# Unread TensorE products in front of the first unit's logits and two waits of the loop, in a peridynamic-attention and FFN block on eight cores

## Chip, cores and metric

The kernel runs on all 8 cores of one Trainium2 chip, in two dies of four. Each core computes one sequence of 512 tokens by itself; nothing is exchanged. The time is the device time in microseconds of the slowest core, and the number to compare is the median of several runs. The profile shows one execution, on its slowest core (core 4) unless another is named.

## What is computed

One post-layernorm block on x of 8 x 512 x 256, all float32. Cut to what matters:

```python
disp = x @ W_disp.T            # 16 heads of 16 features
val  = x @ W_val.T
strain = disp_window - disp    # 64 earlier tokens of each token
fused  = strain @ strain_fused_w.T + strain_fused_b      # 32 features
bond   = gelu(fused[:16] + pos_feat) @ bond_out_w
damage = sigmoid(gelu(fused[16:]) @ damage_out_w + damage_out_b)
weights = softmax(bond - 10 * damage)                    # over the 64, causal
x = layernorm(x + (weights @ val_window) @ c_proj_w.T)
h = gelu(x @ ternary(W1).T + b1)
x = layernorm(x + h @ ternary(W2).T + b2)
```

## The kernel before

Tokens go in four blocks of 128 (TB). The window of 64 offsets is cut into 16 units of four offsets (UNITS, UW), so a core works through 64 units, g = 0 to 63; unit g belongs to block g // 16. Four units make a round r (GRP), whose logits gather in one PSUM bank, `lg_ps[r % 2]`.

A unit passes through four engines. VectorE subtracts nine of the 16 heads and GpSimd the other seven (`strain`, lines 623 and 564): the features of earlier tokens (`past`) minus those of the block's own tokens, which VectorE reads from the PSUM tensor `now_ps` and GpSimd from the SBUF copies `now0` and `now`. ScalarE applies the gelu in place (`gelu`, line 436). TensorE weighs the result into the logits bank (`unit_logits`, line 888) and counts `slot_used`. The ring between them has seven slots, and both subtracting engines run five units ahead (SLOTS, LEAD). GpSimd and VectorE wait for `slot_used` before they write a slot again.

When a round is complete, VectorE copies its bank to SBUF (`logits_out`, line 617, which counts `lg_evac` up by one for each round), TensorE turns it into `lt_ps` (`turn_logits`, line 902), ScalarE takes the tanh of one half, and VectorE combines both halves (`combine`, counting `logit_done`). `turn_logits(r)` waits for `lg_evac` of r + 1 and for `logit_done` of r, since `lt_ps` has to be read before it is written again.

Before each block of units, TensorE computes the block's own features into `now_ps` (`project_now(b)`, line 869). It may overwrite them only when VectorE has made its last strain of the block before, so it waits for `diff_dve` of 16 b; VectorE's first strain of the new block waits for `now_full`. `project_now(b)` stands in TensorE's program just ahead of unit 16 b - 6, that is unit 26 for b = 2. The values of the earlier tokens for blocks 1 to 3 come another way: TensorE makes `features(b)`, VectorE copies them (`features_out`, line 611, counting `feat_evac`), and the sync engine's queue writes them to DRAM and reads them back shifted into `past` and `now` (lines 405 to 412). The first such part leaves when features 0 and 1 are copied, and both strain engines wait for it before unit 16. A softmax (`maximum`, `less_maximum`, `exponentials`), a skewed trip of the weights through DRAM (`skewed`, `load_bands`), the turn of the bands, the product with the values, the projection, the layernorm and the feed-forward part follow for each block, between the units of later blocks.

The order of work on each engine is written out by hand. Every engine walks through the same numbered steps, four to a unit (BEAT); the tables `..._AT` say at which step each piece of other work stands. Each engine executes its own list in order and waits by semaphores. In a step the other work comes first and the unit last. Of weight here: `logits_out(r)` stands at step 16 (r + 1) + OUT_AT[r]. For r = 5 this is 96 + 12 = 108, and strain 31, the last of block 1, stands at the end of step 104. On TensorE `project_now(2)` stands in step 104 too. In step 108 VectorE has, in this order, the copy, a quarter of the ternary weights, `combine(4)` and strain 32. `turn_logits(4)` stands in step 80 of TensorE, `features(1)` and `displacement(2)` in step 16, `displacement(1)` in step 12. VectorE has the second copy of displacements in step 16 and the second copy of features in step 20, with strain 9 and `logits_out(0)` between.

The kernel already has unread products: eight at its start (line 1072), and 20 pairs in the tail (`keep_warm`, line 1062). Three places in the code matter:

```python
OUT_AT = (4, 4, 8, 8, 0, 12, 8, 12, 16, 12, 4, 0, -4, 40, 64, 76)
TURN_AT = (4, 20, 12, 16, 0, 20, 28, 24, 24, 20, 16, 12, 20, 48, 52, 56)
g % UNITS == UNITS - LEAD - 1 and g // UNITS + 1 < TB     # project_now of the next block
```

Of the kernel before, what the change touches and what calls it, by code (L numbers as in the profile page):

```python
# [12 lines left out]
P = 128  # L13
# [11 lines left out]
UNITS = W // UW  # L25
GRP = 4
# [15 lines left out]
LEAD = 5  # L42
# [30 lines left out]
BEAT = 4  # L73
FILL_AT = (296, 316, 328, 336, 344, 348, 360, 380, 384, 392, 404, 484, 512, 520, 540, 544, 548, 552, 556, 560)
FILL = 2
EARLY_ATTN_AT = (524,)
LATE_TURN_AT = (528, 584)
DISP_AT = (12, 16, 20)
# [21 lines left out]
def chunk_on_act(k):  # L100

    return k % 2 == 1
# [13 lines left out]
def post_ln_block(nc, xT, x_rows, dispT, strain_pack, diag_pack, small_pack, bias_rows, val_proj, w1T, w2T, out):  # L116
# [3 lines left out]
    with ExitStack() as ctx:  # L120
        def sb(name, *shape, dtype=F32):
            return ctx.enter_context(nc.sbuf_tensor(name, list(shape), dtype))

        def sem(name):
            return ctx.enter_context(nc.semaphore(name))
# [37 lines left out]
        ident = sb("ident", P, P)  # L163
        ones = sb("ones", P, P)
# [17 lines left out]
        def ps(name):  # L182
            return ctx.enter_context(nc.psum_tensor(name, [P, 512], F32))

        lg_ps = [ps("lg_ps0"), ps("lg_ps1")]
        lt_ps = ps("lt_ps")
# [6 lines left out]
        zeros_done, pool_made, ident_made = sem("zeros_done"), sem("pool_made"), sem("ident_made")  # L193
# [15 lines left out]
        lg_evac, lt_full = sem("lg_evac"), sem("lt_full")  # L209
# [16 lines left out]
        def wait(eng, s, n):  # L226

            if n > 0:
                eng.wait_ge(s, n)
# [9 lines left out]
        def listed(step, at):  # L239

            return [n for n in range(len(at)) if step == at[n]]
# [79 lines left out]
        def chunks_out(eng, n):  # L321

            on_act = sum(chunk_on_act(k) for k in range(n))
            wait(eng, chunk_act, on_act)
            wait(eng, chunk_dve, n - on_act)
# [275 lines left out]
        def _(dve):  # L601
# [94 lines left out]
            def band_turned(b, n):  # L696
                dve.wait_ge(pt_full, HG * b + n + 1)
                wait(dve, pv_done, HG * b + n - 1)
                nc.vector.tensor_copy(pt_sb[:, n % 2, :, :].rearrange("p h t -> p (h t)"),  # L699
                                      band_bank(b, n)).then_inc(pt_evac, 1)  # L700
# [11 lines left out]
            def early_attention():  # L712
                dve.wait_ge(pv_done, HG * TB - 1)
                attention_rows(TB - 1, weigh_bank(TB - 1, 0), slice(0, NH // 2 - 2), TB)
# [70 lines left out]
            for step in range(STEPS):  # L785
# [23 lines left out]
                for n in range(HG):  # L809
                    for b in due(step, COPY_AT[n]):  # L810
                        band_turned(b, n)
                for _ in listed(step, EARLY_ATTN_AT):
                    early_attention()
# [19 lines left out]
        def _(pe):  # L833
# [25 lines left out]
            def now_rows(hg, r, bank, b):  # L859

                rows = slice(QUAD * hg, QUAD * (hg + 1))
                return nc.tensor.matmul(paired(bank)[:, r, :, :], group_w[rows, r, :, :].rearrange("p o f -> p (o f)"),  # L862
                                        shift[rows, :, UW - 1 + b * P:UW - 1 + (b + 1) * P], start=True, stop=True)

            def now_bank(hg):

                return sum_ps[:] if hg == HG - 1 else now_ps[:, HPG * hg:HPG * (hg + 1), :].rearrange("p h t -> p (h t)")

            def project_now(b):
                pe.wait_ge(disp_evac, b + 1)  # L870

                wait(pe, diff_dve, UNITS * b)
                for r in range(PAIR):
                    for hg in range(HG if b == 0 else HG - 1):
                        ins = now_rows(hg, r, now_bank(hg), b)
                ins.then_inc(now_full, 1)
# [24 lines left out]

            def turn_logits(r):
                pe.wait_ge(lg_evac, r + 1)

                if r == 0:
                    pe.wait_ge(tern_step, 4)
                wait(pe, logit_done, r)
                for h in range(HPG):
                    to = lt_ps[:].rearrange("p (y a w j g) -> p a j g y w", y=2, a=PARTS, w=RW, j=2)
                    ins = nc.tensor.transpose(to[:, h // 2, h % 2, :, :, :],  # L910
                                              lg_sb[:, r % 2, h * P:(h + 1) * P], ident[:])
                ins.then_inc(lt_full, 1)
# [149 lines left out]
            def keep_warm(n):  # L1062

                if n == 0:
                    pe.wait_ge(lg_evac, ALL // GRP - 1)
                for _ in range(FILL):
                    nc.tensor.matmul(lg_ps[0][:, 0:P], ones[:], ident[:], start=True, stop=True)  # L1067
# [10 lines left out]
            pe.wait_ge(disp_evac, 1)  # L1078
            project_past()
            project_now(0)  # L1080
            pe.wait_ge(small_in, 16)
            chunks_out(pe, CHUNKS)
            for i in range(UW):
                ins = nc.tensor.matmul(lg_ps[0][FEAT * i:FEAT * (i + 1), 0:UNITS], ppw,
                                       rel.rearrange("p (u i) -> p i u", i=UW)[:, i, :], start=True, stop=True)
            ins.then_inc(pos_full, 1)
            pe.wait_ge(zeros_done, 3)
            pe.wait_ge(pool_made, 5)
            pe.wait_ge(ident_made, 1)
            for step in range(STEPS):  # L1090
                for _ in listed(step, TOTAL_AT):
                    ternary_sum()
# [6 lines left out]
                for r in rounds_due(step, TURN_AT):  # L1099
                    turn_logits(r)  # L1100
# [17 lines left out]
                if step in units:  # L1118
                    g = step // BEAT
                    if g % UNITS == UNITS - LEAD - 1 and g // UNITS + 1 < TB:  # L1120
                        project_now(g // UNITS + 1)
                    unit_logits(g)
# [55 lines left out]
```

## Time and profile before

| | |
|---|---|
| three runs, us | 202.0, 202.24, 202.7 (median 202.24) |
| the profiled execution, us | 201.89 |
| its spans by core, us | 197.8 to 200.1, core 4 the longest |
| mean granted TensorE clock by core | 0.931 to 0.946 |
| busy on core 4 | TensorE 86%, VectorE 77%, ScalarE 74%, GpSimd 69% |

The time of an execution is some 1.8 us more than the span of its slowest core; the sum of the prediction is made against 201.89. A row of a timeline gives start, duration in us, engine, line, operation, tiles and shape, how many instructions are merged, and in brackets the idle time before it with what ended it. A float32 product of TensorE makes two records, a transpose one. Durations of TensorE are modelled at their ends, so consecutive rows overlap by a little. PE is TensorE, PEld its weight loads, DVE VectorE, ACT ScalarE, POOL GpSimd. The granted clock is given as a share of 2.4 GHz.

### The profile page before, as it was taken

The numbers are of one execution on the slowest core, as the hardware profiler recorded it, in microseconds if no ns is written. First come the engines' busy times: TensorE is split into PE (matmuls) and PEld (weight loads), VectorE is DVE, ScalarE is ACT, GpSimd is POOL, SyncE is SP. The second block draws the span as 40 slices with busy tenths as digits, with TensorE's granted clock in tenths as the row PEclk, the third lists the DMA queues.
The fourth block names the chain that finished last, engine by engine and source line by source line (L and its number), as shares of the span: only waits on it lengthen the run. The fifth ranks groups of instructions, "written<-read, shape, count | busy, mean of one in ns | idle before, by whom it ended". The sixth has DMA issues, their size and how long they took to land.

```text
span 200.1 us, 3921 instructions; the slowest of 8 cores (197.8 to 200.1 us)
## 1 busy us (share of the span) xinstructions
PE 172.9 (86%) x1450; PEld 103.5 (52%) x1450; DVE 154.4 (77%) x215; ACT 149.1 (74%) x117; POOL 137.9 (69%) x97
## 2 busy tenths in 40 slices
PE   7829999869919919999889999997899999989991
PEld 7505654433411413444247545432683789878990
DVE  3399689899999999999999899889955595045302
ACT  2169999959899999999999999999899145200020
POOL 4779999389999999999999799949961000000101
PEclk9985699997975996999999999999999999999999
DMA  4997039839999181000000740000183003600000
GB/s 114 182 313 236 11 75 186 197 89 189 197 242 302 47 231 51 3 0 5 0 0 3 184 130 29 0 2 5 39 174 132 0 0 89 210 20 29 0 0 26
DMA packets 14787, 18.74 MB, mean 94 GB/s; under 512 B 1424, under 2 KB 11952, under 8 KB 14768
## 3 DMA queue, kind: packets, MB, share of 16 engines
q1 hardware_dynamic: 14336, 17.97, 36.4%
q10 hardware_dynamic: 432, 0.52, 0.9%
q8 instruction: 11, 0.18, 0.4%
q14 instruction: 8, 0.07, 0.1%
HBM read 12.98 MB, written 5.51 MB: 92 GB/s over the span
## 4 chain that ended last, share of the span: by engine, by line
PE 40%; DVE 29%; issue 14%; DMA 8%; SPq 4%; DVEq 1%; ACT 1%; POOL 1%; POOLq 0%; ACTq 0%
DVE ring L629 14%; PE lg_ps L896 14%; PE turn_ps L943 4%; PE sum_ps L1058 4%; DVE now_ps L679 3%; PE sum_ps L960 3%; DMA band<-band_scratch 3%; SPq L410 3%; DMA now<-features 2%; PE sum_ps L842 2%; PE now_ps L862 2%; PE lt_ps L1072 2%; DVE E_ L670 2%; DVE lg_sb L621 2%; PE turn_ps L854 1%
## 5 line engine op out<-in xcount | busy, mean ns | idle before, releaser
L573 POOL TENSOR_TENSOR ring<-past,now 128x896 f32<-128x896 f32 (+7 forms) x64 | 125.4, 1997 | 6.4 <-DMA now<-features 3.7
L442 ACT ACTIVATE ring<-ring,posb 128x2048 f32<-128x2048 f32 (+7 forms) x64 | 117.3, 1894 | 2.4 <-POOL ring L573 2.2
L629 DVE TENSOR_TENSOR ring<-past,now_ps 128x1152 f32<-128x1152 f32 (+7 forms) x64 | 79.8, 1277 | 2.6 <-PE now_ps L862 0.8
L896 PE MATMUL lg_ps<-ring,small 128*32 128x512 f32 (+14 forms) x512 | 67.3, 631 | 2.8 <-ACT ring L442 2.8
L583 POOL TENSOR_TENSOR rstd<-ve,minus_half 128x1 f32<-128x1 f32 x8 | 4.4, 551 | 49.2 <-DVE ve L752 49.2
L896 PEld LDWEIGHTS lg_ps<-ring,small 128*32 128x32 f32 x512 | 12.8, 115 | 25.2 <-issue 17.4
L910 PE MATMUL lt_ps<-ident,lg_sb 128*128 128x128 f32 x64 | 11.0, 297 | 7.2 <-DVE E_ L670 7.1
L910 PEld LDWEIGHTS lt_ps<-ident,lg_sb 128*128 128x128 f32 x64 | 7.3, 150 | 17.4 <-issue 16.8
L1058 PE MATMUL sum_ps<-w,hT 128*128 128x256 f32 x64 | 14.9, 381 | 0.0
L451 ACT ACTIVATE th<-lt_ps,half_bias 128x256 f32<-128x256 f32 x16 | 7.4, 464 | 9.9 <-PE lt_ps L910 9.8
L748 DVE BATCH_NORM_STATS2 stats<-sum_ps 128x6 f32<-128x256 f32 x8 | 3.4, 431 | 12.6 <-PE sum_ps L1058 11.3
L1058 PEld LDWEIGHTS sum_ps<-w,hT 128*128 128x128 f32 x64 | 11.9, 190 | 2.3 <-ACT hT L466 0.8
L699 DVE COPY pt_sb<-turn_ps 128x512 f32<-128x512 f32 x12 | 8.3, 689 | 4.1 <-PE turn_ps L943 4.0
L621 DVE COPY lg_sb<-lg_ps 128x512 f32<-128x512 f32 x16 | 11.0, 686 | 0.5 <-PE lg_ps L896 0.5
L1067 PE MATMUL lg_ps<-ident,ones 128*128 128x128 f32 x80 | 10.2, 276 | 0.0
L862 PE MATMUL now_ps<-shift,group_w 32*128 32x256 f32 x48 | 5.1, 435 | 5.7 <-DVE ring L629 5.7
L1067 PEld LDWEIGHTS lg_ps<-ident,ones 128*128 128x128 f32 x80 | 9.7, 192 | 0.3
L960 PEld LDWEIGHTS sum_ps<-V,pt_sb 128*64 128x64 f32 x192 | 6.4, 137 | 6.4 <-DVE pt_sb L699 4.2
L943 PEld LDWEIGHTS turn_ps<-ident,band 128*128 128x128 f32 x48 | 6.3, 194 | 6.4 <-issue 5.4
L699 DVE COPY pt_sb<-now_ps 128x512 f32<-128x512 f32 x4 | 2.7, 689 | 8.8 <-PE now_ps L943 8.5
L943 PE MATMUL turn_ps<-ident,band 128*128 128x128 f32 x48 | 8.4, 298 | 0.3
L477 ACT COPY oT_sb<-now_ps 128x128 f32<-128x128 f32 x1 | 0.3, 266 | 10.4 <-PE now_ps L971 10.4
(131 smaller groups left out, 222.5 us busy)
## 6 DMA issues: line engine op xcount, KB each, us to landing
band<-band_scratch SPq DMA_DIRECT2D x8, 512.0 KB, 5.3
past<-features SPq DMA_DIRECT2D x4, 512.0 KB, 10.6
band_scratch<-E_ SPq DMA_DIRECT2D x4, 512.0 KB, 13.0
band_scratch<-E_ SPq DMA_DIRECT2D x14, 128.0 KB, 2.4
w<-w1T SPq DMA_DIRECT2D x1, 1024.0 KB, 7.3
w<-w2T SPq DMA_DIRECT2D x1, 1024.0 KB, 12.1
past<-features SPq DMA_DIRECT2D x4, 256.0 KB, 6.5
now<-features SPq DMA_DIRECT2D x4, 224.0 KB, 10.9
```

The source lines that it names most:

```text
L442: nc.scalar.activation(v, v, ACT.Gelu, bias=posb[:, u:u + 1]).then_inc(gelu_done, 1)
L573: nc.gpsimd.tensor_tensor(to, before, at, ALU.subtract).then_inc(diff_pool, 1)
L621: nc.vector.tensor_copy(lg_sb[:, r % 2, :], lg_ps[r % 2][:]).then_inc(lg_evac, 1)
L629: nc.vector.tensor_tensor(to, before, at, ALU.subtract).then_inc(diff_dve, 1)
L699: nc.vector.tensor_copy(pt_sb[:, n % 2, :, :].rearrange("p h t -> p (h t)"), band_bank(b, n)).then_inc(pt_evac, 1)
L862: return nc.tensor.matmul(paired(bank)[:, r, :, :], group_w[rows, r, :, :].rearrange("p o f -> p (o f)"), shift[rows, :, UW - 1 + b * P:UW ...
L896: ins = nc.tensor.matmul(lg_ps[r % 2][32 * hg:32 * hg + 32, :].rearrange("p (h t) -> p h t", h=HPG)[:, :, lo:P], wlog[:, s, :], ring[:, g ...
L910: ins = nc.tensor.transpose(to[:, h // 2, h % 2, :, :, :], lg_sb[:, r % 2, h * P:(h + 1) * P], ident[:])
L943: ins = nc.tensor.transpose(band_bank(b, n)[:, h * P:(h + 1) * P], band[:, n // 2, :, n % 2 * HPG + h], ident[:])
L960: ins = nc.tensor.matmul(weigh_bank(b, n)[W * half:W * (half + 1), VW * head:VW * (head + 1)], pt_sb[:, n % 2, h, W * half:W * (half + 1)] ...
L1058: ins = nc.tensor.matmul(y, hT[:, f, :], w2[:, f, :], start=False, stop=(f == FC - 1))
L1067: nc.tensor.matmul(lg_ps[0][:, 0:P], ones[:], ident[:], start=True, stop=True)
```

## The change

Three groups of products whose result nobody reads, each `ones` by `ident`, 128 x 128 by 128 columns, are added to TensorE's program. Ten go into `lt_ps` behind the eight tiny products of the position features and ahead of unit 0's logits; the wait for `ident_made` moves up ahead of them. Eighteen go into `lg_ps[0]` ahead of `turn_logits(4)`, behind its wait for `lg_evac` of 5 and ahead of its wait for `logit_done`. Eighteen go into `lg_ps[1]` ahead of `project_now(2)`, ahead of its wait for `diff_dve` and behind a new wait for `lg_evac` of 6, which keeps them from overwriting the logits of round 5.

```diff
+NOW_HOLD = {2: 18}
+HEAD_FILL = 10
+HOLD = {4: 18}
...
             def project_now(b):
                 pe.wait_ge(disp_evac, b + 1)
 
+                if NOW_HOLD.get(b):
+                    r = (UNITS * b - LEAD - 1) // GRP
+                    pe.wait_ge(lg_evac, r)
+                    for _ in range(NOW_HOLD[b]):
+                        nc.tensor.matmul(lg_ps[(r + 1) % 2][:, 0:P], ones[:], ident[:], start=True, stop=True)
                 wait(pe, diff_dve, UNITS * b)
...
             def turn_logits(r):
                 pe.wait_ge(lg_evac, r + 1)
+                for _ in range(HOLD.get(r, 0)):
+                    nc.tensor.matmul(lg_ps[r % 2][:, 0:P], ones[:], ident[:], start=True, stop=True)
...
             chunks_out(pe, CHUNKS)
+            pe.wait_ge(ident_made, 1)
             for i in range(UW):
...
             ins.then_inc(pos_full, 1)
+            for _ in range(HEAD_FILL):
+                nc.tensor.matmul(lt_ps[:, 0:P], ones[:], ident[:], start=True, stop=True)
             pe.wait_ge(zeros_done, 3)
             pe.wait_ge(pool_made, 5)
-            pe.wait_ge(ident_made, 1)
```

## Rows read from the trace of the kernel before

**Rows 1.** The page: the span, then busy tenths and clock in 40 slices.

```profile
span 200.1 us, 3921 instructions; the slowest of 8 cores (197.8 to 200.1 us)
...
DVE  3399689899999999999999899889955595045302
...
PEclk9985699997975996999999999999999999999999
```

**Rows 2.** The chain that ended last, 8 to 45 us: start, us, what.

```profile
21.73 2.02 PE turn_ps L854 x4
23.77 0.70 DVE band L614
```

**Rows 3.** The timeline of TensorE, 0 to 45 us.

```profile
10.99 0.26 PE L1084 MATMUL lg_ps<-small 16*32 16x16 f32 x8 [1.13 <-ACT now L446]
14.01 2.57 PE L896 MATMUL lg_ps<-ring,small 128*32 128x320 f32 x16 [2.76 <-ACT ring L442]
...
27.89 1.13 PE L854 MATMUL turn_ps<-shift,diag_w 128*128 128x256 f32 x4
```

**Rows 4.** Stretches: window, its us, five engines' busy time, clock, DMA.

```profile
13.00:14.00 1.00, 0.00 (x0) 0.02 (x1) 1.00 (x3) 0.89 (x2) 1.00 (x2) 0.72 1.02 325
14.00:23.50 9.50, 9.46 (x48) 5.05 (x49) 8.30 (x11) 9.41 (x13) 9.50 (x7) 0.50 0.52 158
```

**Rows 5.** The timeline of VectorE, 0 to 40 us.

```profile
18.16 2.04 DVE L629 TENSOR_TENSOR ring<-past,now_ps 128x756 f32<-128x756 f32 x2
20.70 0.43 DVE L768 COPY shift<-sum_ps 128x256 f32<-128x256 f32 x1 [0.49 <-PE sum_ps L842]
...
23.77 0.69 DVE L614 COPY band<-turn_ps 128x512 f32<-128x512 f32 x1 [0.97 <-PE turn_ps L854]
```

**Rows 6.** The timeline of GpSimd, strain 16.

```profile
40.54 4.14 POOL L573 TENSOR_TENSOR ring<-past,now 128x896 f32<-128x896 f32 x2 [3.74 <-DMA now<-features]
```

**Rows 7.** The timeline of TensorE, unread products at the start and in the tail.

```profile
1.05 3.79 PE L1072 MATMUL lt_ps<-ones 128*128 128x128 f32 x16 [1.05 <-POOL ones L528]
...
163.53 4.18 PE L1067 MATMUL lg_ps<-ident,ones 128*128 128x128 f32 x36
```

**Rows 8.** The timeline of TensorE in the loop.

```profile
35.92 1.14 PE L862 MATMUL now_ps<-shift,group_w 32*128 32x256 f32 x12 [0.87 <-DVE ring L629]
...
59.12 1.09 PE L910 MATMUL lt_ps<-ident,lg_sb 128*128 128x128 f32 x4 [4.23 <-DVE E_ L670]
...
74.42 1.68 PE L862 MATMUL now_ps<-shift,group_w 32*128 32x256 f32 x12 [4.65 <-DVE ring L629]
76.02 1.94 PE L896 MATMUL lg_ps<-ring,small 128*32 128x512 f32 x8
...
83.37 1.07 PE L896 MATMUL lg_ps<-ring,small 128*32 128x512 f32 x8
```

**Rows 9.** The timeline of VectorE, 54 to 80 us.

```profile
54.93 0.69 DVE L621 COPY lg_sb<-lg_ps 128x512 f32<-128x512 f32 x1
...
69.13 5.14 DVE L629 TENSOR_TENSOR ring<-past,now_ps 128x1152 f32<-128x1152 f32 x4
74.18 0.69 DVE L621 COPY lg_sb<-lg_ps 128x512 f32<-128x512 f32 x1
...
78.14 1.35 DVE L629 TENSOR_TENSOR ring<-past,now_ps 128x1152 f32<-128x1152 f32 x1
```

**Rows 10.** Stretches as in rows 4, core 4, where the clock rises.

```profile
78.00:78.50 0.50, 0.47 (x3) 0.50 (x4) 0.50 (x2) 0.50 (x1) 0.34 (x1) 0.71 0.00 0
```

**Rows 11.** The timeline of TensorE on core 0, 71 to 80 us.

```profile
73.10 2.08 PE L862 MATMUL now_ps<-shift,group_w 32*128 32x256 f32 x12 [5.04 <-DVE ring L629]
```

**Rows 12.** Stretches as in rows 4, on core 0.

```profile
79.00:80.00 1.00, 1.00 (x12) 0.20 (x8) 1.00 (x2) 1.00 (x2) 0.35 (x1) 0.70 0.07 16
```

**Rows 13.** The timeline of GpSimd, strains 33 to 41.

```profile
78.16 18.72 POOL L573 TENSOR_TENSOR ring<-past,now 128x896 f32<-128x896 f32 x9 [0.20 <-PE lg_ps L896]
```

**Rows 14.** The timeline of VectorE, the fourth turned band of block 0.

```profile
89.06 0.69 DVE L699 COPY pt_sb<-turn_ps 128x512 f32<-128x512 f32 x1 [0.26 <-PE turn_ps L943]
```

## The prediction

> **What bounds the kernel now.** I began with the head of the page: the slowest core's span is 200.1 us, and the row of the granted TensorE clock, 5 us to a digit, shows three places below full between 10 and 80 us [rows 1]. Those are where unread products could matter. Then I read the chain of work that ended last, to see whether TensorE is on it there. From 14.01 to 23.75 us the chain is TensorE without a break, ending in the second block of features and VectorE's copy of it [rows 2], and behind that copy stand the feature DMAs for which GpSimd waits until 40.54 [rows 6]. So the head's low clock lies on the path. The timeline of TensorE tells why the clock falls: eight tiny products at 10.99 us, then 2.76 us of waiting for the first gelu [rows 3], and a clock of 0.50 from 14 to 23.5 us [rows 4]. The third view is the loop: TensorE waits 4.23 us ahead of the logit turn at 59.12 and 4.65 us ahead of `project_now(2)` at 74.42 [rows 8]. What has to be read there is what VectorE does at that moment, since every new wait of the change is on its counter `lg_evac` [rows 9].
>
> **Prices of one product.** One product of `ones` with `ident` is two records. At full clock 36 records (18 products, just the size of both loop fillers) are busy 4.18 us, 0.232 each; at the start of the kernel 16 records (8 products) take 3.79 us, 0.474 each [rows 7]. That is the half-rate level, 1.2 GHz against 2.4.
>
> **Part 1, HEAD_FILL, 10 products.** They start when the eight tiny products are done, 11.25 us, with the clock still up on this core, and take 10 x 0.232 = 2.3 us, to 13.6. Unit 0's logits can't start before 14.01, since they wait for ScalarE [rows 3], so the filler is covered with 0.4 us to spare. The `ident` wait that moves up costs nothing: the mask is made in the first two microseconds. What comes of it: the clock stays up, and TensorE does the work of 14 to 23.5 us at about half the time (a block of features 2.02 us in the chain, 1.13 at full clock [rows 2, 3]). The gain isn't those 4 us, because ScalarE and VectorE set the pace next. VectorE is the one that the feature DMAs wait for, and its own waits on TensorE in this stretch are 0.49 us ahead of the second displacement copy and 0.97 ahead of the features copy [rows 5]. With TensorE fast, the second displacements are long done when VectorE comes by at 18.16 + 2.04 = 20.20; the features follow its 0.43 us copy and take 1.13, so they are there at 21.8, before VectorE is free for them: its work in between ended at 23.77 - 0.97 = 22.80 and now ends 0.49 sooner, at 22.3. Both waits go: **-1.46 us**. The landing of the DMAs moves by the same amount, and GpSimd, idle 3.74 us for it, starts earlier by all of it [rows 6]; from there VectorE, ScalarE and GpSimd work almost without a gap to 74 us. Bounds: a gain of 1.46; or a loss, if the clock is already down when the filler starts: 10 x 0.474 = 4.7 us from 11.25 ends at 16.0, 2.0 us behind the start of unit 0. I take the gain, since the row nearest to it, 13 to 14 us, has a mean of 0.72, so that the clock is up until well after the filler's start and even most of its length [rows 4].
>
> **Part 2, HOLD, 18 products ahead of `turn_logits(4)`.** The wait for `lg_evac` was there before. The copy that it needs ends at 54.93 + 0.69 = 55.6 [rows 9]; 4.18 us at full clock end at 59.8, against a wait that ends at 59.12 [rows 8]. So the turn may come 0.7 us later, but at full clock (it took 1.09, cold) and so do the three units behind it. Nothing waits for either: the next thing that TensorE does for others and that is late is behind the pause at 69.7 to 74.4. I cost this part at **0**; without that cover it would cost 0.7.
>
> **Part 3, NOW_HOLD, 18 products ahead of `project_now(2)`.** This is the part that decides. For b = 2 the code makes r = (32 - 5 - 1)//4 = 6, so TensorE now waits until six logit banks are copied out. The copies of the first five are done by 55.6; the sixth stands in VectorE's program behind strain 31, the last strain of the old block, and runs at 74.18 for 0.69 us. The four strains ahead of it run from 69.13 to 74.27 [rows 9]. The old wait was for strain 31 alone. So the filler can't lie in the 4.65 us of waiting: it starts when they are over, at 74.87 instead of 74.42 (**+0.45**), and `project_now(2)` stands behind all 18 products.
>
> Their length hangs on the clock. TensorE has then been idle for 5 us or more, and after shorter waits the records show it at half rate: `project_now(2)` itself is busy 1.68 us against 1.14 for the same twelve records at 35.92, and the unit after it 1.94 against 1.07 at 83.37 [rows 8]. After restarting at 74.42 this core got the full clock back in the half microsecond from 78.0, some 3.8 us later [rows 10]; core 0 restarted at 73.10 [rows 11] and has it back only at 79.6, 6.5 us later [rows 12]. So the filler lasts from 3.8 + (18 - 8.0) x 0.232 = 6.1 us to 6.5 + (18 - 13.7) x 0.232 = 7.5 us, the middle is **+6.8**. The bounds are 4.18 (all fast) and 18 x 0.474 = 8.5 (all slow). In return the filler pays the half rate, so `project_now(2)` and unit 26 no longer do: 0.54 + 0.87 = **-1.41**. The Trainium skill, page "TensorE: Matmul & The Clock Gate", section "What's actually happening", says that the throttled state is the default and that sustained activity releases it; by that rule also the products that are to raise the clock are paid at the low one, which is what those restarts show and why I don't take 4.18.
>
> Who waits behind it: on TensorE unit 26's logits and the band turns of block 0. On VectorE strain 32, which needs `now_ps`; it had 3.3 us of other work after the copy and began at 78.14, so it hides only that much. GpSimd waits for unit 26 before strain 33 already, by 0.20 us at 78.16, and so has nothing to hide the delay behind [rows 13]. Does it all reach the end? VectorE takes the fourth turned band at 89.06, after 0.26 us of waiting for TensorE [rows 14], so TensorE sets the time from 74.42 to there, and VectorE is nine tenths busy or more in every 5 us slice from there to 110 us, at the next block's `project_now` [rows 1]. I find no slack that takes the delay up.
>
> **Sum** on the profiled execution, 201.89 us: -1.46 + 0 + 0.45 + 6.8 - 1.41 = +4.4, so **206.2** (205.6 to 207.0 by the two lengths of the filler). The three runs of before have a median of 202.24, 0.35 above the profiled one.
>
> **Rivals.** *The filler lies in the wait and keeps the clock up.* Then there is no delay, and head and loop give 1.46 + 1.41: 199.0 us. It decides if the sixth copy ends by about 69.9, when TensorE begins to wait; the row has it at 74.18, and only if VectorE's order were other than I read would that change. By the table of the section "Why this matters for your kernels" of the same page of the Trainium skill, which warns of pauses between bursts, closing the gaps should bring this. I give it 0.08.
> *The filler comes late but runs fast.* If the products kept in front of the turn shorten the fall, or a dense burst is granted the clock sooner than these restarts, it lasts 4.18: 201.89 - 1.46 + 0.45 + 4.18 - 1.41 = 203.7. Chance 0.12.
> *The head gives nothing.* On cores whose clock is down before the filler starts or falls in spite of it, the 1.46 are lost: 207.7; and with the filler itself slow up to 2.0 more. Only the slowest core counts, so one is enough. Chance 0.15.
> *The delay is absorbed.* If VectorE and GpSimd could catch up behind 89 us, or some other order of waits holds the end, there would be about no change, 202. Against it is VectorE's row of nines. Chance 0.05.
>
> **How the numbers follow.** My case has 0.60. The likeliest case gives 206.2, its own range is 205.0 to 207.4. The range of 203.5 to 208.3 takes in the fast filler and most of the lost head, and leaves out 199.0, 202 and the far end of the lost head. Faster by over 0.3% (what a measurement here can tell from no change is about that): 0.09; within 0.3%: 0.04; slower: 0.87.
>
> **What would show it.** Head: a granted clock of 1.00 from 14 to 24 us, the features copy of line 614 near 22.3, the DMA landing 1.5 us earlier. Part 2: no half-rate stretch between 59 and 65 us. Part 3: the 18 products start only when the sixth copy of line 621 has ended, near 73.4 with the head's gain; some half of them are near 0.47 us apart; VectorE has a new wait of 2 us or more ahead of strain 32, GpSimd one of some 4 us. If the products are seen before that copy, or GpSimd's new wait is missing, the prediction is wrong.

## The result, and the profile after it

The changed kernel takes 205.78 us (median of four runs, 205.64 to 206.0) beside 202.22 before: a ratio of 1.017, 95% interval 1.015 to 1.019. The forecast was 206.2, slower. The profiled execution took 205.72, with spans of 201.1 to 204.0 us by core (before 197.8 to 200.1), and core 4 is again the longest. The mean granted clock rose from 0.93 to 0.95 by core to 0.96 to 0.98: TensorE's clock is higher and the kernel slower. Some executions of any of these kernels show one die at a lower granted clock and take longer; they are left out of the ratios, the mean spans and the traces used below.

The page of the changed kernel, core 4 (part 1, the clock's row of part 2, two groups of part 5):

```profile
span 204.0 us, 4104 instructions; the slowest of 8 cores (201.1 to 204.0 us)
...
PEclk9999999969999757999999999999999999999997
...
L879 PE MATMUL lg_ps<-ident,ones 128*128 128x128 f32 x36 | 7.0, 385 | 7.3 <-DVE lg_sb L624 7.3
```

Against [rows 1] the dips near 10 to 25 us and near 60 us are gone. The one near 75 to 80 us has become longer, three slices from 66 to 81 us, and a small one, which was at 45 to 50 us and which the prediction doesn't count among its three, is now at 41 to 46. The 18 products ahead of `project_now(2)` (now line 879) were busy 7.0 us, and the 7.3 us of idle time in front of them ended with VectorE's logits copy. All lines of the kernel are three or more numbers later than before: the copy is 624, VectorE's strains 632, GpSimd's 576, the unit logits 904, `project_now` 865.

**The head.** The timeline of TensorE, 8 to 45 us, against [rows 3]:

```profile
11.14 2.50 PE L1099 MATMUL lt_ps<-ident,ones 128*128 128x128 f32 x20
13.97 0.74 PE L904 MATMUL lg_ps<-ring,small 128*32 128x320 f32 x8 [0.34 <-ACT ring L445]
...
20.55 1.13 PE L857 MATMUL turn_ps<-shift,diag_w 128*128 128x256 f32 x4 [1.31 <-DVE shift L771]
```

The timeline of VectorE over the same stretch, against [rows 5], and that of GpSimd, against [rows 6]:

```profile
20.08 0.42 DVE L771 COPY shift<-sum_ps 128x256 f32<-128x256 f32 x1
...
22.09 0.68 DVE L617 COPY band<-turn_ps 128x512 f32<-128x512 f32 x1
```

```profile
38.58 4.15 POOL L576 TENSOR_TENSOR ring<-past,now 128x896 f32<-128x896 f32 x2 [1.79 <-DMA now<-features]
```

Unit 0's logits start as before (13.97 against 14.01) after 0.34 us of waiting, and a block of features takes 1.13 us. Both of VectorE's waits are gone: no bracket stands behind the two copies. The features copy starts at 22.09, 1.68 us earlier, and GpSimd's strain 16 at 38.58, 1.96 us earlier.

**The loop.** The timeline of TensorE, 50 to 96 us, against [rows 8]:

```profile
53.72 4.29 PE L913 MATMUL lg_ps<-ident,ones 128*128 128x128 f32 x36 [0.80 <-DVE lg_sb L624]
57.84 0.60 PE L920 MATMUL lt_ps<-ident,lg_sb 128*128 128x128 f32 x4
58.37 2.78 PE L904 MATMUL lg_ps<-ring,small 128*32 128x512 f32 x24
...
73.14 7.01 PE L879 MATMUL lg_ps<-ident,ones 128*128 128x128 f32 x36 [7.35 <-DVE lg_sb L624]
80.07 1.14 PE L865 MATMUL now_ps<-shift,group_w 32*128 32x256 f32 x12
81.14 1.07 PE L904 MATMUL lg_ps<-ring,small 128*32 128x512 f32 x8
```

The first filler lies in the wait but for its last 0.8 us, and keeps the clock up: the turn takes 0.60 us instead of 1.09. What the turn waits for, `combine`, has ended at 56.59 + 0.41 = 57.00, and the turn starts at 57.84. The second looks the same in the code and does the opposite. It is behind its wait, not in it. VectorE and GpSimd wait for what stands behind it, as their timelines tell (against [rows 9] and [rows 13]):

```profile
52.98 0.68 DVE L624 COPY lg_sb<-lg_ps 128x512 f32<-128x512 f32 x1
...
56.59 0.41 DVE L673 SCALAR_TENSOR_TENSOR E_<-th,lt_ps 128x256 f32<-128x256 f32 x1
...
67.25 5.14 DVE L632 TENSOR_TENSOR ring<-past,now_ps 128x1152 f32<-128x1152 f32 x4
72.31 0.68 DVE L624 COPY lg_sb<-lg_ps 128x512 f32<-128x512 f32 x1
...
81.37 1.35 DVE L632 TENSOR_TENSOR ring<-past,now_ps 128x1152 f32<-128x1152 f32 x1 [5.03 <-PE now_ps L865]
```

```profile
82.41 18.68 POOL L576 TENSOR_TENSOR ring<-past,now 128x896 f32<-128x896 f32 x9 [6.38 <-PE lg_ps L904]
```

The sixth copy runs 1.87 us earlier than before (72.31 against 74.18), the strain behind it 3.23 us later, after 5.03 us of idle VectorE. The chain of waits of the changed kernel, 70 to 84 us, has the whole filler on it:

```profile
72.39 0.61 DVE lg_sb L624
73.00 0.14 issue
73.14 7.01 PE lg_ps L879 x36
80.14 1.07 PE now_ps L865 x12
```

And the stretches of core 4, with columns as in [rows 4], show what clock it ran at:

```profile
14.00:16.00 2.00, 1.43 (x17) 0.35 (x17) 2.00 (x3) 2.00 (x2) 2.00 (x3) 1.00 1.05 282
58.00:60.00 2.00, 2.00 (x21) 0.75 (x22) 1.93 (x3) 2.00 (x2) 2.00 (x3) 1.00 1.06 420
69.00:70.00 1.00, 0.00 (x0) 0.00 (x0) 1.00 (x2) 1.00 (x2) 1.00 (x2) 0.50 0.85 184
78.00:79.00 1.00, 1.00 (x7) 1.00 (x7) 0.00 (x0) 0.90 (x1) 0.00 (x0) 0.54 0.00 0
79.00:80.00 1.00, 1.00 (x11) 0.95 (x9) 0.00 (x0) 0.00 (x0) 0.00 (x0) 1.00 0.00 0
```

Full in the head and at the turn; half while TensorE waits at 69 us; half through most of the filler, back near 79 us, when the products are nearly done and VectorE and GpSimd stand still (their busy times are 0.00).

### The profile page after: what moved, and what is told of

It reads as the page before. It is cut to its first block, busy times and chain, and to the rows that moved or that the text cites. A ratio compares the mean times of both kernels' runs of the same rounds, so it can differ in the third digit from the quotient of the medians.

```text
span 204.0 us, 4104 instructions; the slowest of 8 cores (201.1 to 204.0 us)
## 1 busy us (share of the span) xinstructions
PE 178.1 (87%) x1542; PEld 113.6 (56%) x1542; DVE 154.4 (76%) x215; ACT 149.7 (73%) x117; POOL 137.9 (68%) x97
## 4 chain that ended last, share of the span: by engine, by line
PE 34%; DVE 24%; issue 18%; DMA 12%; POOL 6%; SPq 3%; ACT 1%; DVEq 1%; POOLq 0%; ACTq 0%
DVE ring L632 12%; PE lg_ps L904 10%; DMA band<-band_scratch 5%; POOL ring L576 5%; PE turn_ps L953 4%; PE lg_ps L879 3%; DVE now_ps L682 3%; PE sum_ps L970 3%; DMA band_scratch<-E_ 3%; PE sum_ps L1068 3%; DMA now<-features 2%; PE lt_ps L1082 2%; DMA features<-band 2%; DVE lg_sb L624 1%; POOL E_ L582 1%
## 5 line engine op out<-in xcount | busy, mean ns | idle before, releaser
L904 PE MATMUL lg_ps<-ring,small 128*32 128x512 f32 (+14 forms) x512 | 62.1, 586 | 1.2 <-ACT ring L445 1.2
L904 PEld LDWEIGHTS lg_ps<-ring,small 128*32 128x32 f32 x512 | 12.3, 110 | 21.7 <-issue 16.6
L879 PE MATMUL lg_ps<-ident,ones 128*128 128x128 f32 x36 | 7.0, 385 | 7.3 <-DVE lg_sb L624 7.3
L879 PEld LDWEIGHTS lg_ps<-ident,ones 128*128 128x128 f32 x36 | 6.8, 298 | 8.2 <-issue 8.2
L624 DVE COPY lg_sb<-lg_ps 128x512 f32<-128x512 f32 x16 | 10.9, 684 | 0.5 <-PE lg_ps L904 0.5
L1077 PE MATMUL lg_ps<-ident,ones 128*128 128x128 f32 x80 | 10.2, 276 | 0.0
L1077 PEld LDWEIGHTS lg_ps<-ident,ones 128*128 128x128 f32 x80 | 9.7, 192 | 0.3
```

Source lines behind the costliest of these rows:

```text
L624: nc.vector.tensor_copy(lg_sb[:, r % 2, :], lg_ps[r % 2][:]).then_inc(lg_evac, 1)
L879: nc.tensor.matmul(lg_ps[(r + 1) % 2][:, 0:P], ones[:], ident[:], start=True, stop=True)
L904: ins = nc.tensor.matmul(lg_ps[r % 2][32 * hg:32 * hg + 32, :].rearrange("p (h t) -> p h t", h=HPG)[:, :, lo:P], wlog[:, s, :], ring[:, g ...
```

## The experiments

**How the runs are read.** Each ratio is to runs of the kernel before that were made beside it on the same chip (medians there 202.6 to 203.8 us). The time is that of the slowest of eight cores, which varies by more than the parts here. So I also use the mean span of the eight cores over the runs of a kernel, less that of the kernel before beside it. From each profiled execution I took more numbers, again as a mean of the eight cores: how long after the start of the sixth logits copy `project_now(2)` starts, how long after it GpSimd's strain 42 starts (the first behind the nine strains of [rows 13]), and how long after it the span ends. They leave the head out. I call the last one the tail. Before, they are 0.23, 23.7 and 125.7 us. Each comes from one execution, so a few tenths of a tail say nothing.

My theory was the prediction's sum. The rivals that were left were that the new wait or the filler in front of the turn has a part in the loss, and that the head gives nothing. And one question was open: is a full clock behind 74 us worth anything if nothing is delayed for it?

**The head alone** (`e1_head_only`).

```diff
-NOW_HOLD = {2: 18}
-HOLD = {4: 18}
+NOW_HOLD = {}
+HOLD = {}
```

> Only the ten products of the head are kept. My theory: the head by itself gains what VectorE's two waits on TensorE were worth and a little more. In the trace of the changed kernel the sixth logits copy starts at 72.31 instead of 74.18 us, so 1.9 us: 200.3 us, 0.991 of before. Rival, that the whole change costs only because of the loop's late filler, and that the head gives nothing that reaches the end: 202.2. Rival, that the gain is the 1.46 us of the two waits alone: 200.8.

Ratio 0.995 (0.991 to 0.998), mean span -1.17 us. The sixth copy starts at 72.78 us in the mean of the cores, 0.71 earlier than before. The head gives something, which refutes that rival, but less than the 0.991 that was expected, and not more than the two waits.

**Head and turn, nothing ahead of `project_now(2)`** (`e2_no_now_hold`, and once more as `e12_none_again`).

```diff
-NOW_HOLD = {2: 18}
+NOW_HOLD = {}
```

> Head filler and the eighteen products ahead of the logit turn, without those ahead of project_now(2). My theory: the middle filler is free and brings nothing, since the turn has 1.8 us to spare before its tanh and TensorE idles afterwards: the same as the head alone, 200.3 us. Rival: the full clock from 59 to 65 us brings the units forward and with them GpSimd and ScalarE: 199 us. Rival: the turn 0.6 us late is passed on: 200.9.

> Head filler and the eighteen products ahead of the logit turn, none ahead of project_now(2), again as the pair of the kernel with zero products. Theory and rival as there: this one at 0.994 of before in both, and the other at 0.991 or at 0.987.

Ratios 0.994 (0.991 to 0.997) and 0.988 (0.984 to 0.992), mean span -1.32 and -1.46 us, on two chips. Beside `e1_head_only`, the filler in front of the turn makes the clock there full and moves the end by 0.15 us of mean span, less than these runs tell apart. The whole loss is in the third part.

**The third part alone** (`e3_now_only`).

```diff
-HEAD_FILL = 10
-HOLD = {4: 18}
+HEAD_FILL = 0
+HOLD = {}
```

> Only the eighteen products ahead of project_now(2), with their wait. My theory: 0.45 later start, 6 to 7.5 us of filler, 1.4 given back by the full clock behind it: 202.2 + 5.8 = 208.0 us, ratio 1.029. Rival, that the loss comes of all three fillers together (they heat or load something that all share): about 204. The sum of parts is then read as 208.0 - 1.9 = 206.1 against 205.8 for all three.

Ratio 1.025 (1.021 to 1.030), mean span +4.78 us. The parts add up within 0.2 us: -1.32 and +4.78 give +3.46, and the whole change, run again (below), gives +3.67.

**The copy of the sixth logits taken earlier, with all fillers kept** (`e4_early_copy`). If the copy is at the head of the wait, the products can lie in the wait.

```diff
-OUT_AT = (4, 4, 8, 8, 0, 12, 8, 12, 16, 12, 4, 0, -4, 40, 64, 76)
+OUT_AT = (4, 4, 8, 8, 0, 0, 8, 12, 16, 12, 4, 0, -4, 40, 64, 76)
```

> The whole change, but VectorE copies the logits of round 5 twelve steps sooner, right behind strain 28 (OUT_AT[5] is 0 instead of 12), so that the products can start at about 69.5 us in place of 73.1 and end about when strain 31 does. My theory: the delay goes, the clock is up all the way from the head through project_now(2), and the 1.4 us of half rate behind it are gained: 202.2 - 1.9 - 1.4 = 198.9 us. Rival, that VectorE, not TensorE, sets the end and project_now at full clock is worth nothing: 200.3. Rival, that the products themselves cost, wherever they lie: above 203.

Ratio 0.996 (0.992 to 1.000), mean span -0.75 us: the loss is gone, but not more than that, for it is still 0.6 us behind the same kernel without the filler. The 198.9 that was expected was missed by far. The timeline of TensorE and the stretches on its slowest core, core 2, tell why:

```profile
70.42 5.88 PE L879 MATMUL lg_ps<-ident,ones 128*128 128x128 f32 x36 [3.56 <-DVE lg_sb L624]
76.23 1.14 PE L865 MATMUL now_ps<-shift,group_w 32*128 32x256 f32 x12
```

```profile
70.00:71.00 1.00, 0.58 (x5) 0.61 (x6) 1.00 (x2) 1.00 (x2) 1.00 (x2) 1.00 0.91 197
71.00:72.00 1.00, 1.00 (x9) 1.00 (x9) 1.00 (x2) 1.00 (x1) 1.00 (x1) 0.72 0.02 4
72.00:73.00 1.00, 1.00 (x6) 1.00 (x6) 1.00 (x2) 1.00 (x2) 1.00 (x2) 0.50 0.72 123
```

TensorE still waits 3.56 us for the copy. The clock is full when the products start and falls a microsecond later, while they run; it is full again in the stretch from 75 us. So the filler takes 5.88 us instead of about 4.2 and ends after strain 31. On core 3, after 3.59 us of the same waiting, the clock did not fall and the filler took its short length:

```profile
70.14 4.26 PE L879 MATMUL lg_ps<-ident,ones 128*128 128x128 f32 x36 [3.59 <-DVE lg_sb L624]
```

On the seven other cores, all after 3.55 to 3.58 us of waiting, it took 5.6 to 6.9 us: by their stretches the clock had fallen before the products started on cores 0, 5, 6 and 7, and after it on 1, 2 and 4. So after one and the same pause the filler had either price.

**The new wait alone, no products** (`e6_wait_only`).

```diff
-NOW_HOLD = {2: 18}
+NOW_HOLD = {2: 0}
...
-                if NOW_HOLD.get(b):
+                if b in NOW_HOLD:
```

> The whole change with no product ahead of project_now(2): only its new wait for the sixth logits copy is left. My theory: the wait alone lets project_now(2) start 0.45 us later, at half rate as before; VectorE has 3.3 us of other work after that copy, and what stands behind is TensorE's own row of products and band turns: 0.3 to 0.5 us above the kernel without it, so about 0.996 of before. Rival, that the new wait and not the products is the delay, for instance by holding up the semaphore or the units behind: 4 us above, about 1.017 of before.

Ratio 0.994 (0.991 to 0.997), mean span -1.03 us. `project_now(2)` starts 0.56 us later, and the tail is 126.2 instead of 125.7; by the ratio it can't be told from no wait. That the new wait and not the products is the delay is refuted.

**9 and 27 products** (`e7_now_half`, `e10_now_27`).

```diff
-NOW_HOLD = {2: 18}
+NOW_HOLD = {2: 9}
```

> The whole change with 9 products ahead of project_now(2) instead of 18. My theory: TensorE has idled over 7 us and all nine are at half rate, 9 x 0.45 = 4.1 us; with 0.45 for the wait, and with half or all of the 1.4 of the work behind still at half rate on many cores, +3.8 against the kernel without them, so 1.6 us less than with 18: ratio about 1.012. Rival, that every product costs the same 0.23: 9 of them cost 2.1, ratio about 1.004. Rival, that the loss is a step that the first product brings: the same as with 18.

```diff
-NOW_HOLD = {2: 18}
+NOW_HOLD = {2: 27}
```

> The whole change with 27 products ahead of project_now(2). The second nine cost 1.8 us in the mean of the cores (16.5 between the kernels with 9 and 18 by ratio: 1.007 to 1.021). My theory: a third nine come wholly at full clock with nothing left to give back, 9 x 0.223 = 2.0 us more than with 18, ratio 1.030. Rival, that the delay has other slack to eat, or none of it is passed on by GpSimd: below 1.025. Rival, that they are at half rate too: 4 us more, 1.040.

Ratios 1.007 (1.004 to 1.011) and 1.026 (1.021 to 1.032), mean span +1.65 and +5.28 us. The 1.030 expected of 27 products lies within the interval. The timelines of the slowest core of each, 9 products on core 0:

```profile
73.46 4.18 PE L879 MATMUL lg_ps<-ident,ones 128*128 128x128 f32 x18 [7.36 <-DVE lg_sb L624]
...
79.03 1.35 DVE L632 TENSOR_TENSOR ring<-past,now_ps 128x1152 f32<-128x1152 f32 x1 [2.37 <-PE now_ps L865]
```

and 27 products on core 7:

```profile
74.48 7.96 PE L879 MATMUL lg_ps<-ident,ones 128*128 128x128 f32 x54 [7.34 <-DVE lg_sb L624]
...
83.67 1.35 DVE L632 TENSOR_TENSOR ring<-past,now_ps 128x1152 f32<-128x1152 f32 x1 [5.99 <-PE now_ps L865]
```

Nine products take 4.18 us on six of the cores, which is 0.464 each, just what 18 take at full clock: there the first nine are all paid at half rate. On the two others they took 3.98 and 3.94. The ratio of 1.007 alone wouldn't tell this from nine fast products, for which 1.004 was expected, and it lies below the 1.012 of the theory; the length in the trace tells it.

**The changed kernel again, on this chip** (`e9_after_again`).

> The changed kernel once more, beside the others on their chip. My theory: the parts add up. Head about -1.2 and late filler about +4.8 in the mean of the cores give +3.6, ratio 1.017 to 1.019 as before. Rival, that the fillers of head and turn, which let TensorE idle longer ahead of the late filler, change its price by more than 1 us: outside 1.012 to 1.024.

Ratio 1.021 (1.016 to 1.027), mean span +3.67 us. The row of lengths, with all that was measured:

| products | mean span against before, us | `project_now(2)` after the copy, us | strain 42 after the copy, us | tail, us |
|---|---|---|---|---|
| none (e12) | -1.46 | 0.23 | 23.6 | 125.3 |
| wait alone (e6) | -1.03 | 0.79 | 24.3 | 126.2 |
| 9 (e7) | +1.65 | 4.89 | 26.6 | 128.4 |
| 18 (e9) | +3.67 | 7.13 | 28.6 | 130.8 |
| 27 (e10) | +5.28 | 8.96 | 30.5 | 132.6 |

The first nine cost 2.68 us of mean span over the wait alone, 0.30 each; the next eighteen 5.28 - 1.65 = 3.63, 0.20 each. What these eighteen take, 8.96 - 4.89 = 4.07 us, goes nearly whole to the end. Only the first nine give something back: they move `project_now(2)` by 4.1 us and the end by 2.7.

The fourth column has the delay on GpSimd, which waits for unit 26 ahead of strain 33 ([rows 13] and its row after the change). From its strain 42 to the end it is 101.7 to 102.1 us in all five kernels, and 102.0 before, so what is late at strain 42 is late at the end. What the first nine give back is won ahead of that point: with nine products `project_now(2)` takes 1.39 us in the mean and unit 26 1.06, with the wait alone 2.08 and 1.94. That is 1.6 us less, and strain 33 starts 2.5 us later instead of 4.1.

**Products that need no bank** (`e8_zero_sum`, and once more as `e11_zero_again`). A sum of zeros onto the open logits of unit 24 and 25 can run right behind unit 25, without any copy. The second factor is the first columns of `xp`, which are zero, so nothing is changed in the logits.

```diff
-NOW_HOLD = {2: 18}
+NOW_HOLD = {2: 25}
...
-                    pe.wait_ge(lg_evac, r)
...
-                        nc.tensor.matmul(lg_ps[(r + 1) % 2][:, 0:P], ones[:], ident[:], start=True, stop=True)
+                        nc.tensor.matmul(lg_ps[r % 2][:, 0:P].rearrange("p (c n) -> p c n", c=CC), ones[:], xp[:, :, 0:W], start=False, stop=False)
```

> The filler ahead of project_now(2) made so that it can really lie in the wait: 25 products of ones by zeros, summed onto the logits of round 6 (which they leave as they are) and without a wait for any copy, so that they follow unit 25 at once. My theory: they run from about 66.5 to 72.2 us at 0.23 each, the clock stays up, project_now(2) starts when strain 31 ends and takes 1.14 us, and what TensorE then gains, 1.4 us on most cores, reaches the end: ratio 0.994 - 0.007 = 0.987. Rival, that VectorE's order and GpSimd's pace set the end and the full clock behind 74 us is worth little: 0.994. Rival, that products with zeros don't keep the clock: half rate from 70 us on, the filler lasts 8 us or more and the time is above 0.998.

> The kernel with 25 summed zero products in the wait ahead of project_now(2), again, now beside the kernel that has none there, on one chip. Theory: TensorE gains up to 1.4 us behind 74 us, but nobody waits for it, as VectorE begins strain 32 when its own list gets there: 0 to 0.5 us better than without, ratios 0.991 and 0.994. Rival, that the 1.4 us reach the end: 0.987 against 0.994.

Ratios 0.991 (0.988 to 0.994) and 0.991 (0.987 to 0.995), mean span -1.48 and -1.44 us; 0.987 was expected of the first. The timeline of TensorE on the slowest core of `e11_zero_again`, core 7, and its stretches:

```profile
68.36 5.85 PE L878 MATMUL lg_ps<-xp,ones 128*128 128x128 f32 x50
74.93 1.14 PE L865 MATMUL now_ps<-shift,group_w 32*128 32x256 f32 x12 [0.72 <-DVE ring L632]
```

```profile
68.00:74.00 6.00, 6.00 (x54) 5.64 (x50) 5.93 (x7) 5.97 (x5) 6.00 (x4) 1.00 0.51 111
74.00:77.00 3.00, 2.27 (x22) 0.87 (x21) 2.93 (x5) 3.00 (x2) 3.00 (x2) 1.00 0.88 302
```

Here the filler does what the change's name says: it lies in the wait, the clock stays full, and `project_now(2)` takes 1.14 us right behind strain 31. The same place without any filler, on the slowest core of `e12_none_again`, core 3:

```profile
74.36 2.08 PE L865 MATMUL now_ps<-shift,group_w 32*128 32x256 f32 x12 [6.58 <-DVE ring L632]
```

0.94 us slower in this one step, and yet at the end they are level. `e11_zero_again` and `e12_none_again` ran beside each other on one chip: ratios 0.991 and 0.988, mean span -1.44 and -1.46 us, tails 125.6 and 125.3. (`e8_zero_sum` and `e2_no_now_hold`, 0.991 and 0.994, ran on two.) The full clock here is worth nothing that these runs can tell.

For VectorE the reason is in the rows of before: it had 3.3 us of other work between the copy and strain 32, so `project_now(2)` at half rate was already in time. For GpSimd it isn't so. Its timeline on core 4, first without products, then with the sum of zeros:

```profile
77.44 18.82 POOL L576 TENSOR_TENSOR ring<-past,now 128x896 f32<-128x896 f32 x9 [0.63 <-PE lg_ps L904]
```

```profile
65.97 28.99 POOL L576 TENSOR_TENSOR ring<-past,now 128x896 f32<-128x896 f32 x14
```

Its wait for unit 26 is gone, and strain 42 starts 22.9 us after the copy instead of 23.6. These 0.7 us, all that GpSimd can gain there, don't appear at the end. What takes them up behind strain 42 isn't shown.

## Why the prediction was right

The forecast was right in sign and near in size, and its mechanism, a filler behind its own wait that GpSimd and VectorE wait for, is shown. Two terms of the sum were mis-sized, and part of the nearness is luck. By its own steps:

- **Part 1, -1.46.** The clock was 1.00 from 14 to 24 us on all eight cores, both of VectorE's waits went, and the features copy came 1.68 us earlier on core 4, a little more than forecast. It was read from a core where the wait ahead of that copy was the longest, 0.97 us; on the others it was nothing to 0.97. At the end, the head's two cases without the third part give 1.2 to 1.5 us of mean span, and 0.5 to 1.2% of the time. It doesn't all arrive on every core: with the head alone the sixth copy is 0.71 us earlier in the mean of the cores, with all fillers 1.54 (and 0.1 in `e12_none_again`, on another chip). The chain of waits of `e1_head_only` on its slowest core, core 4, shows a place where it can be lost:

```profile
24.31 3.95 DMA features<-band
...
32.81 6.93 DMA now<-features
```

  There GpSimd and VectorE wait on two DMAs, 10.9 us together. From the end of the features copy to GpSimd's strain 16 took 15.7 to 16.5 us on the cores that waited for it before and 15.65 to 17.55 in this run. On core 4 it took 17.25 instead of 16.08: of the 1.51 us by which the features copy was earlier, 0.34 were left at strain 16 and 0.33 at the sixth copy. The prediction said "the landing of the DMAs moves by the same amount"; it moves by that less what the trip itself varies by.
- **Part 2, 0.** Confirmed, and the 0.7 too. The turn starts 57.84 - 52.98 = 4.86 us after its copy, before it was 59.12 - 54.93 = 4.19; it is earlier than before only because its copy ran 1.95 us sooner. Nobody waits for the turn there: the end didn't move beyond the 0.15 us between `e1_head_only` and `e2_no_now_hold`.
- **Part 3, the new wait, +0.45.** It moves `project_now(2)` by 0.56 us. At the end it is at most that: 0.3 to 0.4 of mean span, which the ratios can't tell from nothing.
- **Part 3, the filler, +6.8.** On core 4 it runs from 73.14 to 80.07, 6.93 us. On the other cores it was 5.55 to 6.93, about 6.2 in the mean. The row of lengths shows the form that was taken, some nine at half rate and then full. **This term was mis-sized** by some 0.6 us in the mean: it is the middle between two restarts, and the later one, core 0's 6.5 us, which gives 7.5, was longer than any of the eight fillers, while core 4's 3.8 us, which gives 6.1, was near their mean.
- **Part 3, what comes back, -1.41.** **Mis-sized too**: the tail of the changed kernel is 130.4 us, 4.7 more than before, while `project_now(2)` starts 7.02 - 0.23 = 6.8 later, so about 2.1 come back. Nearly all of it is won before strain 42, which starts 4.8 us later. The prediction adds up the half rate of two steps on core 4, where `project_now(2)` took 1.68 us. On core 0 the half rate lasted longer [rows 12], and `project_now(2)` alone took 2.08 us there [rows 11], 0.94 more than at full clock.
- **Together**, part 3 was forecast at 0.45 + 6.8 - 1.41 = 5.84. Core 4's tail grew from 200.1 - 74.18 = 125.92 to 204.0 - 72.31 = 131.69 us, by 5.77; the mean of the cores grew by 4.7, in `e9_after_again` by 5.1 and in `e3_now_only` by 4.2. On core 4 the sixth copy came 1.87 us earlier, so its span grew by 5.77 - 1.87 = 3.9 against the forecast 4.4; the mean span of the same two executions grew by 3.1.
- **What was luck.** The errors of the filler and of what comes back both make the forecast too high, by more than 206.2 against 205.78 shows. In the profiled execution the slowest core was again core 4, which the sum was made for; in the other three runs it was core 3, 7 and 1. And the sum was put on the profiled 201.89: on the median of 202.22 it would have given 206.6 against 205.78.
- **The give-back itself** was worth something only behind a delay. `e11_zero_again` has the full clock without the filler's delay, and gains nothing by it. The prediction's rival "the filler lies in the wait and keeps the clock up" put it at 1.41 us on top of the head, 199.0; built so, the mean span fell by 1.44 us, no more than the 1.17 to 1.46 of the head without it.

The rival that the filler comes late but fast is refuted by 7.01 us at line 879 and by 5.6 us or more on every core; that the delay is absorbed, by the tails. The page "TensorE: Matmul & The Clock Gate" of the Trainium skill, section "What's actually happening", has the throttled state as the default that sustained activity releases. The restarts here agree: on six of eight cores nine products at 0.464 us each, then the full rate.

A version that beats both is in the runs: head filler, with or without that of the turn, and either nothing or the sum of zeros ahead of `project_now(2)`, 0.5 to 1.2% below the kernel before. Between these the runs can't choose.

## What to carry to other kernels

Before an idle stretch of TensorE is filled to keep its clock, look where the filler's own wait ends: only products that can start at the beginning of the idle time lie inside it. Those behind a wait are added to whatever stands behind them, and here the first nine of them were paid at half rate. And look at who waits for the step that the full clock makes faster, and for how long: here VectorE had other work for longer than the slow step lasted and GpSimd waited 0.6 us, and a full clock in place of a half one brought nothing at the end. A running sum of zeros onto an open bank is a filler that needs no free bank and so no wait.

## What was not expected of the hardware

In `e4_early_copy` the granted clock of core 2 was still full when TensorE started again after 3.56 us, and fell about a microsecond into the products; on core 3 after 3.59 us it didn't fall at all. So the row of the clock must be read a little beyond the pause that made it fall. And products with a factor of zeros held the clock as well as others do: 50 records in 5.85 us, all in stretches at 1.00.
